# Blockwise product x·W by a seven-product (Strassen) scheme in place of the plain product

### What is the reference?

```python
Wh = jnp.matmul(h, W)                       # (32,512,1024) x (1024,1024), float32
Wh = Wh.reshape(B, N, H, F).transpose(0, 2, 1, 3)
Wh1 = jnp.matmul(Wh, a[:, :, :F, :])
Wh2 = jnp.matmul(Wh, a[:, :, F:, :])
e = jax.nn.leaky_relu(Wh1 + Wh2, negative_slope=ALPHA)
att = jnp.where((adj == 0)[:, None, :, :], NEG_INF, e)
att = jax.nn.softmax(att, axis=-1) * adj_weight[:, None, :, :]   # adj_weight is adj
h_prime = jnp.matmul(att, Wh)
...
return _layernorm(x + jax.nn.elu(h_prime), axis=-1)
```

### Which lines change?

Two row tiles (a "pair") of x, in two column blocks, and W in 2x2 blocks of 512x512 are multiplied by a seven-product scheme in place of eight block products. Combinations of the blocks of W are made once. For each pair GpSimd makes four sums of blocks of x (128x512 each), ScalarE rounds the seven left operands and VectorE subtracts their low parts. Products accumulate in PSUM; three times per pair ScalarE copies an intermediate sum to SBUF and VectorE adds it to a later one. The residual x is now added by a DMA that accumulates, issued by GpSimd, and no longer by VectorE. The batches are written out in full, without the hardware loop. The softmax is done in two halves of two tiles (before: three tiles and one), and the aggregation uses three banks of PSUM (before: two).

```diff
+P1, P2, P5, P6, P3, P7, P4 = range(7)
+STEPS = 7
+SLOTS = 3
+LEAD = 2
...
+        def place(m, p):
+            if p == P1:
+                return 0 if m == 0 else STEPS * m - 1
+            if p == P4:
+                return STEPS * m + (STEPS if m < PAIRS - 1 else STEPS - 1)
+            return STEPS * m + p
+        def x_operand(m, p):
+            return (x11[m % 2], x12, xq[0], xq[1], xq[0], x21, x22[m % 2])[p]
...
# TensorE
+            def product(m, p):
+                g = place(m, p)
+                slot = g % SLOTS
+                bank = (Y[m % 2], X, Z, Y[m % 2], Z, Y[m % 2], Y[m % 2])[p]
+                opens = p in (P1, P2, P5)
...
+                if p in (P6, P3, P7):
+                    pe.wait_ge(copied, 3 * m + p - P6 + 1)
+                if p == P4:
+                    pe.wait_ge(C_ready, 3 * m + C22 + 1)
+                pe.wait_ge(x_low_ready, g + 1)
+                for k in range(KH):
...
+                    nc.tensor.matmul(bank[:], high, W_high[:, p, k, :], start=(opens and k == 0), stop=False, ...)
+                    nc.tensor.matmul(bank[:], high, W_low[:, p, k, :], start=False, stop=False, ...)
+                    done = nc.tensor.matmul(bank[:], low, W_high[:, p, k, :], start=False, stop=(k == KH - 1), ...)
+                done.then_inc(step_done, 1)
...
# ScalarE
+            def keep(m, i):
+                act.wait_ge(step_done, place(m, (P1, P5, P6)[i]) + 1)
+                if m > 0:
+                    act.wait_ge(C_ready, 3 * (m - 1) + (C11, C22, C12)[i] + 1)
+                source = (Y[m % 2], Z, Y[m % 2])[i]
+                nc.scalar.activation(part[i][:], source[:], ACT.Copy).then_inc(copied, 1)
...
+                    act.wait_ge(C_ready, 3 * m + e + 1)
+                    source = (X, Z, U)[e]
+                    nc.scalar.activation(target, source[:], ACT.Copy).then_inc(Wh_high_ready, 1)
...
# VectorE
-            def add_x(m, b, t, place=exp_place):
-                dve.wait_ge(exp_ready, m + 1)
-                dve.wait_ge(x_loaded[t], 16 * (b + 1))
-                nc.vector.scalar_tensor_tensor(place[t], place[t], -1.0, x_tile[:, t, :],
-                                               ALU.add, ALU.add).then_inc(residual_ready, 1)
+            def finish_C(m, e):
+                if e == C11:
+                    dve.wait_ge(step_done, place(m, P2) + 1)
+                    dve.wait_ge(copied, 3 * m + 1)
+                    done = nc.vector.tensor_tensor(X[:], X[:], part[0][:], ALU.add)
+                elif e == C12:
+                    dve.wait_ge(step_done, place(m, P3) + 1)
+                    dve.wait_ge(copied, 3 * m + 3)
+                    done = nc.vector.tensor_tensor(Z[:], Z[:], part[2][:], ALU.add)
+                else:
+                    dve.wait_ge(step_done, place(m, P7) + 1)
...
+                    done = nc.vector.scalar_tensor_tensor(U[:], Y[m % 2][:], -1.0, part[1][:],
+                                                          ALU.mult, ALU.subtract)
+                done.then_inc(C_ready, 1)
...
+                    if s in (1, 4, 5):
+                        finish_C(m, (1, 4, 5).index(s))
+                    if s in (1, 4, 5):
+                        split_Wh(m, (1, 4, 5).index(s))
...
+                    split_x(2 * STEPS * b + i + 1 + LEAD)
...
# GpSimd
+            def sum_x(m, i):
...
+                    done = pool.tensor_tensor(xq[0][:], x21[:], x22[m % 2][:], ALU.add)
...
+                    done = pool.tensor_tensor(xq[1][:], xq[0][:], x11[m % 2][:], ALU.add)
...
+                    done = pool.tensor_tensor(xq[0][:], xq[1][:], x12[:], ALU.add)
...
+                    done = pool.tensor_tensor(x21[:], x21[:], x11[m % 2][:], ALU.add)
...
+            def add_x(n):
+                pool.wait_ge(exp_ready, n + 1)
+                pool.dma_start(elu_place(n), x_rows[n, :, :], accum_op=ALU.add).then_inc(x_added[n % T], 16)
```

More of the change, by code:

```diff
@@ new lines, in gat_layer @@
+        elu_last = at("elu_last", [P, T - 1, D], x_home)
+        adj_home = shared("adj_home", T * N * 4)
+        adjT = at("adjT", [P, T, N], adj_home, F32R)
+        a_pair = at("a_pair", [P, 2 * D], adj_home)
+        raw_home = shared("raw_home", T * N * 4)
+        adjT_raw = at("adjT_raw", [P, T, N], raw_home, I32)
+        adjT_low = at("adjT_low", [P, T, N], raw_home, F32R)
+        x11 = [sb(f"x11_{i}", [P, KH, P]) for i in range(2)]
+        x12 = sb("x12", [P, KH, P])
+        x21 = sb("x21", [P, KH, P])
@@ L64, in gat_layer @@
+        x22 = [sb(f"x22_{i}", [P, KH, P]) for i in range(2)]
+        xq = [sb(f"xq{i}", [P, KH, P]) for i in range(2)]
+        z = sb("z", [P, T, D])
+        elu_own = sb("elu_own", [P, D])
+        part = [sb(f"part{i}", [P, BANK]) for i in range(3)]
+        a_sum = sb("a_sum", [P, D])
+        adj_tile = sb("adj_tile", [P, N], I32)
         adj_sq_sum = sb("adj_sq_sum", [P, T])
@@ L146, in gat_layer, with adj_at_step, adj_at_tile, elu_place @@
         norm_ready = sem("norm_ready")
-        GROUPS = [(0, T - 1), (T - 1, T)]
-        AHEAD = [(0, 1), (2,), (3,), ()]
+        GROUPS = [(0, 2), (2, 4)]
         SOFTMAX_STEPS = 9
[L152 to L159, removed]
+        HALF_ORDER = (1, 0)
+        def place(m, p):
[4 more added lines that the diff above has]
+            return STEPS * m + p
+        PRODUCT_AT = {place(m, p): (m, p) for m in range(PAIRS) for p in range(STEPS)}
+        assert sorted(PRODUCT_AT) == list(range(PRODUCTS))
+        def x_operand(m, p):
+            return (x11[m % 2], x12, xq[0], xq[1], xq[0], x21, x22[m % 2])[p]
+        Q1, Q2, Q4, Q3 = range(4)
+        SUM_OF = {P5: Q1, P6: Q2, P3: Q4, P7: Q3}
+        C11, C12, C22, C21 = range(4)
+        BLOCKS = [(0, 0), (0, 1), (1, 1), (1, 0)]
+        def adj_at_step(b, i):
+            if b == 0 and i in (1, 2, 3, 4):
+                return ((0, i - 1),)
+            if b > 0 and i == 2:
+                return ((b, 3),)
+            if b + 1 < B and i == 12:
+                return ((b + 1, 0),)
+            return ()
+        def adj_at_tile(b, t):
+            return ((b + 1, 1 + t // 2),) if b + 1 < B and t in (0, 2) else ()
+        def elu_place(m):
+            if m // T == B - 1:
+                return (elu_last[:, 0, :], elu_last[:, 1, :], elu_last[:, 2, :], elu_own[:])[m % T]
+            return (elu_own[:], elu_guest[0][:], elu_guest[1][:], elu_own[:])[m % T]
         block = ctx.enter_context(nc.Block())
@@ L188, in _ @@
-            load_adjT(0, 0)
-            load_adj(0, 0)
[L190 to L196, removed]
-                for t in range(T):
[L198 to L219, removed]
@@ new lines, in store @@
+            def store(m):
+                sp.wait_ge(norm_ready, m + 1)
+                sp.dma_start(out_rows[m, :, :], z[:, m % T, :]).then_inc(out_stored[m % T], 16)
+            load_x11(0)
+            for j in range(2):
+                sp.dma_start(W_raw[:, 0, 2 * j:2 * j + 2, :], W_rows[:, 2 * j:2 * j + 2, 0:BANK])\
+                    .then_inc(W_loaded[j], 16)
+            load_x12(0)
+            load_W(2, W_raw[:, 3], KH, slice(0, BANK))
+            load_x21(0)
+            load_x22(0)
@@ new lines, in _, with next_adj @@
+            load_W(3, W_raw[:, 1], 0, slice(BANK, D))
+            load_W(4, z[:, 0:2, :].rearrange("p t (k c) -> p (t k) c", c=BANK), KH, slice(BANK, D))
+            sp.dma_start(a_pair[:], a_row.to_broadcast([P, 2 * D])).then_inc(a_loaded, 16)
+            load_x11(1)
+            load_x22(1)
+            load_adj(0, 0)
+            load_adjT(0)
+            def next_adj(looked_at):
+                for b, t in looked_at:
+                    if t < T - 1:
+                        load_adj(b, t + 1)
+                    elif b + 1 < B:
+                        load_adj(b + 1, 0)
@@ new lines, in _ @@
+            for b in range(B):
+                for i in range(2 * STEPS):
+                    m, s = 2 * b + i // STEPS, i % STEPS
+                    if i == 0 and b > 0:
+                        load_adjT(b)
+                    if s == 1 and m + 1 < PAIRS:
+                        sp.wait_ge(xq_ready, 4 * m + Q4 + 1)
+                        sp.wait_ge(x_low_ready, place(m, P2) + 1)
+                        load_x12(m + 1)
+                    if s == 2 and m + 2 < PAIRS:
+                        sp.wait_ge(xq_ready, 4 * m + Q3 + 1)
+                        sp.wait_ge(x_low_ready, place(m, P1) + 1)
+                        load_x11(m + 2)
+                    if s == 3 and m + 1 < PAIRS:
+                        sp.wait_ge(x_low_ready, place(m, P7) + 1)
+                        load_x21(m + 1)
+                    if s == 6 and m + 2 < PAIRS:
+                        sp.wait_ge(x_low_ready, place(m, P4) + 1)
+                        load_x22(m + 2)
+                    next_adj(adj_at_step(b, i))
+                    if i == (4 if b == 0 else 2):
+                        sp.wait_ge(wide_ready, b + 1)
```

(200 more changed lines are left out.)

604 lines of the change are left out of this document (315 added, 289 removed).

### Where does the old version spend its time?

One profiled execution on the slowest core, in us unless ns is written; L12 is line 12 of the kernel. 1 busy time (PEld: TensorE's weight loads), 2 busy tenths in 40 slices (PEclk: granted clock), 3 DMA queues, 4 the chain that ended last, 5 costly groups with the idle time before them and its releaser, 6 DMA issues.

```text
span 1888.6 us, 28011 instructions
## 1 busy us (share of the span) xinstructions
PE 1861.6 (99%) x8192; PEld 1540.3 (82%) x8192; DVE 1405.1 (74%) x2729; ACT 1006.8 (53%) x1481; POOL 285.8 (15%) x1033
## 2 busy tenths in 40 slices
PE   8999999999999999999999999999999999999996
PEld 6887888888888888888888888888888888888885
DVE  6677777777777777777777777777777777777776
ACT  4445555555555565555555555555556555555556
POOL 1111111111111111111111111111111111111112
PEclk9999999999999999999999999999999999999998
DMA  8234444345444444444444434443444444444422
GB/s 306 102 135 140 155 150 133 133 140 166 149 134 133 152 155 155 132 136 148 139 155 150 133 133 146 167 144 135 132 155 149 155 146 132 139 139 155 150 95 101
DMA packets 98085, 274.01 MB, mean 145 GB/s; under 512 B 14992, under 2 KB 14992, under 8 KB 97936
## 3 DMA queue, kind: packets, MB, share of 16 engines
q1 hardware_dynamic: 98064, 273.74, 43.8%
HBM read 206.57 MB, written 67.11 MB: 145 GB/s over the span
## 4 chain that ended last, share of the span: by engine, by line
PE 97%; DVE 1%; DMA 1%; ACT 1%; POOL 0%; issue 0%; SPq 0%; POOLq 0%; DVEq 0%
PE Wh_ps L234 24%; PE Wh_ps L236 24%; PE Wh_ps L235 24%; PE hp_ps L252 12%; PE hp_ps L254 12%; DMA z<-in_W 1%; DVE W_low L494 0%; POOL rstd L604 0%; POOL var_eps L602 0%; ACT z L314 0%; DVE xT_low L398 0%; ACT W_high L331 0%; DVE Wh_low L422 0%; DVE Wh_a L429 0%; DVE z L412 0%
## 5 line engine op out<-in xcount | busy, mean ns | idle before, releaser
L234 PE MATMUL Wh_ps<-W_high,xT_high 128*128 128x512 f32 x2048 | 797.8, 390 | 8.9 <-DVE xT_low L398 8.8
L236 PE MATMUL Wh_ps<-W_high,xT_low 128*128 128x512 f32 x2048 | 797.4, 389 | 0.0
L235 PE MATMUL Wh_ps<-W_low,xT_high 128*128 128x512 f32 x2048 | 797.4, 389 | 0.0
L234 PEld LDWEIGHTS Wh_ps<-W_high,xT_high 128*128 128x128 f32 x2048 | 385.0, 188 | 89.1 <-DVE xT_low L398 8.8
L235 PEld LDWEIGHTS Wh_ps<-W_low,xT_high 128*128 128x128 f32 x2048 | 385.1, 188 | 79.9
L236 PEld LDWEIGHTS Wh_ps<-W_high,xT_low 128*128 128x128 f32 x2048 | 384.9, 188 | 79.9
L252 PE MATMUL hp_ps<-Wh_high,adjT 128*128 128x512 f32 x1024 | 399.5, 390 | 1.9 <-DVE Wh_low L422 1.9
L254 PE MATMUL hp_ps<-Wh_low,adjT 128*128 128x512 f32 x1024 | 399.3, 390 | 0.0
L422 DVE TENSOR_TENSOR Wh_low<-Wh_ps,Wh_high 128x512 fp32r<-128x512 f32 x256 | 175.8, 687 | 279.3 <-ACT Wh_high L358 279.2
L486 DVE TENSOR_TENSOR z<-hp_ps,att_scale 128x512 f32<-128x512 f32 x256 | 177.0, 692 | 156.8 <-PE hp_ps L254 149.0
L320 ACT ACTIVATE elu_neg<-z,minus_mean 128x1024 f32<-128x1024 f32 x126 | 144.9, 1150 | 264.0 <-DVE minus_mean L416 264.0
(11 more groups left out here) (60 smaller groups left out, 1196.1 us busy)
## 6 DMA issues: line engine op xcount, KB each, us to landing
xT_tile<-in_xT SPq DMA_DIRECT2D x128, 512.0 KB, 5.1
x_tile<-in_x SPq DMA_DIRECT2D x128, 512.0 KB, 3.3
out<-z SPq DMA_DIRECT2D x128, 512.0 KB, 4.2
adjT_tile<-in_adjT SPq DMA_DIRECT2D x128, 256.0 KB, 3.8
adj_tile<-in_adj SPq DMA_DIRECT2D x128, 256.0 KB, 3.0
z<-in_W SPq DMA_DIRECT2D x8, 512.0 KB, 5.4
elu_neg<-in_a SPq DMA_DIRECT2D x1, 1024.0 KB, 8.3
wide_line<-wide_rows SPq DMA_DIRECT2D x32, 0.5 KB, 2.5
```

Of the source, the lines that this page charges most:

```text
L234: nc.tensor.matmul(bank[:], high, W_high[:, k, cols], start=(k == 0), stop=False)
L235: nc.tensor.matmul(bank[:], high, W_low[:, k, cols], start=False, stop=False)
L236: return nc.tensor.matmul(bank[:], low, W_high[:, k, cols], start=False, stop=(k == K - 1))
```

### What were the times without the change?

| | before |
|---|---|
| median of 3 runs | 1890.95 us (1890.81 to 1891.54) |
| the profiled execution, its own time | 1890.36 us |
| its span in the trace | 1888.6 us |
| TensorE matmul busy | 1861.6 us, 99%, 8192 matmuls |
| VectorE busy | 1405.1 us, 74% |
| ScalarE busy | 1006.8 us, 53% |
| GpSimd busy | 285.8 us, 15% |
| mean granted TensorE clock | 0.996 |

### What happened to the run time?

Change in run time: +9.8%.

The changed kernel takes 2075.55 us (2073.32 to 2076.27, 4 runs) beside 1890.88 us of the kernel before on the same chip: 1.098 times as long, 95% interval 1.096 to 1.100. The change costs 185 us where TensorE's shorter list of matmuls alone would have given 174 us back.

The account below looks back on a forecast made before the run. VectorE, hand in hand with ScalarE, was to become the bound: about 58.2 us a batch plus perhaps 0.5 of jitter, 1880 us for 32 batches, plus ends of 27 and some 10, likeliest 1915 us; 8 in 10 between 1785 and 2000.

Parts of the forecast that it names:

- The saving on TensorE: x·W matmuls of a row-tile pair fall from 96 to 84; TensorE needs 52.7 us a batch, 174 us less overall.
- The work of VectorE: VectorE's busy time per batch rises from 43.9 to about 48.2 us through low parts and sums of partial products.
- The sum from single operations: VectorE's 43.9 us a batch, plus 4.7, 4.1 and 0.3, less 4.9 for the adds of x: about 48.2.
- the prediction's sum: Batch time: VectorE's work, its waits for ScalarE and TensorE, about 58.2 us, plus perhaps 0.5 of ScalarE jitter.
- a risk without a price: GpSimd's 128x512 sums, priced by no row, could come late or disturb VectorE; named on the slow side.
- The hand-overs: Behind each finished block of Wh VectorE waits for ScalarE's copy, 0.59 us and a handover, eight times a batch: +5.5 us.
- the 4.5 estimated: Per batch, VectorE's waits after the aggregation and before the second block, and TensorE's wait at the last product: 4.5 us.
- TensorE's wait at the last product of the batch: TensorE waits there for a low part and bank from VectorE, which is some 4 us behind.
- The ends: Outside the batches, 27 us before; some 10 us longer by combinations of W and the DMA that adds x.
- The direction: Whole kernel: slower than before, chance 0.58.
- The other side: Semaphore slack suffices and VectorE's waits overlap; a batch takes about 55 us, the kernel 1795 us; chance of faster 0.37.

Follow-up runs that it names:

- the first experiments: Edits of the changed kernel: GpSimd's sums cut, 1949.89 us; low part of x in hand-overs, 1987.11; sums on VectorE, 2082.67; low parts for two columns, 1988.99.

### Why was the prediction wrong in its time and right in its direction?

**The main cause.** The seven-product scheme took 24 matmuls, 5.4 us, off TensorE's batch and put its last product of each pair at the end of a chain through VectorE and ScalarE, both of which work in program order. In the second pair of a batch that chain is late. TensorE waited 134.8 us for VectorE's sum U (the third finished block of Wh), 46.4 us for low parts of x, 30.2 us for ScalarE's copies, and a batch went from 58.0 to 62.8 us. Three things in this chain were taken away from the changed kernel, each by itself: the standing still of VectorE behind GpSimd's sums of x (these cut to one column: 2075.6 to 1949.9 us), VectorE's idleness while ScalarE rounds a finished block (a low part of x put there: to 1987.1), and the exponents ahead of U (made two steps later: to 2032.8). The first is the largest single cost, 126 us. All three together gave 1848.0 us, below the kernel before.

**The saving on TensorE: right in its count, not in its rate.** 52.7 us a batch at 0.227 us a matmul was forecast for TensorE alone. The count is there (7424), but the matmuls took 0.244 us of busy time each, 123 us more over all. Of this about 73 us are the halved clock, 65 of them behind the 4 us waits, and some 26 are the way of counting: at each of the 158 breaks in the stream the last matmul counts with its full 0.39 us and not with 0.23. The remaining 24 us were not taken apart. TensorE's idle time rose by 235 us, from 27 to 262. Together the 358 us are the 174 us of gain that was lost and the 184 us by which the span grew.

**The work of VectorE: right without GpSimd.** The sum from single operations was 48.2 us busy a batch. With GpSimd's sums cut to one column it was 1566.7 / 32 = 49.0 us, and that kernel's batch of 58.9 us is close to the 58.7 us that the prediction's sum gave. This is the step that failed: the prediction named GpSimd's sums as a risk without a price and entered them as zero. They made VectorE's operations longer by 1696.2 - 1566.7 = 130 us (4.0 us a batch) and cost 126 us of time. They did not come late: ScalarE waited for them 1.0 us in all. In the steady stretch VectorE's batch is 52.2 us busy and 10.6 idle with the sums, 48.4 busy and 10.5 idle without, so the standing still passed into the time one to one. The trace shows the mechanism: an exponent step of 0.20 us takes 1.31 us when a sum on GpSimd started 0.03 us earlier, and ends just behind that sum. The operations hit read two operands from SBUF, or are one exponent step (L704) with one; multiplications and head sums that read PSUM kept their durations (700 and 683 ns).

The Trainium skill, SBUF — State Buffer, section "SBUF: two separate sides", says that VectorE and GpSimd share one pair of SBUF ports by an exclusive lock for the whole instruction, which a VectorE operation with two SBUF inputs or in a two-port mode needs. The trace agrees for the operations with two SBUF operands, and in that they ended after the sum on GpSimd; whether the exponent step with one operand ran in a two-port mode, no row shows. The Trainium skill, GPSIMD Engine Reference, section "Performance versus the Vector engine", gives an add of 2048 float32 elements a partition on GpSimd 1.96 times VectorE's time; here, with 512, it is 1319 / 684 = 1.93 for the shortest of the four sums and 1944 / 684 = 2.84 for the longest, by their means.

**The hand-overs: right in kind, a little too large.** Eight waits of about 0.7 us a batch were forecast (5.5 us); there were six of 0.70 us (133.5 us over 192 waits, 4.2 us a batch), as the fourth block's copy was made while VectorE had other work. Filling them with a low part of x gave 88 us. That the batch without blocking came out within 0.2 us of the forecast is partly luck: the 1.3 us too much here is made up by 2.0 us a batch of waits for ScalarE's high parts of x and squares of the adjacency (27.3 and 36.6 us), which the sum did not have, while VectorE's waits for TensorE took some 3.2 us a batch of the 4.5 estimated.

**TensorE's wait at the last product of the batch: right.** It was seen that VectorE would be some 4 us behind there; the trace has a wait of some 4 us for U in every batch. What was not entered is that the granted clock then fell to half, which cost 2.0 us a batch.

**The ends: mis-sized.** 10 us more were forecast; it is 30. At the start TensorE waits 7.9, 3.9, 3.0, 12.3 and 1.9 us for operands in the first 49 us, where the kernel before waits once, 8.8 us; the combinations of W on GpSimd alone take 6.6 and 5.5 us. At the end each added x is a transfer in the chain (a wait of 7.9 us and one of 4.3).

**The sum.** Against 1915 us the kernel took 2075.6: about 131 us are 4.1 us a batch over 58.7, near the 126 that the blocking costs, and 26 us are the ends (63 in place of 37). The direction was not luck: with the blocking gone the kernel still took 1949.9 us, slower than before. The other side, a batch of 55 us with enough slack in the semaphores, was reached (55.5 us) only with all three burdens gone, the blocking, the idle hand-overs and the exponents ahead of U.

**What fell in the study.** That VectorE's total work binds was the theory of the first experiments and is wrong in that form. With the low parts of x made for two columns only, 237 us less of its busy time gave 87 us; with low parts of x put into the hand-overs, 37 us more went with a gain of 88; and 130 us less blocking gave 126. Moving the exponents gave 43 us with the same operations, but it took 49 us of blocking away too, and TensorE's idle time stayed (262 to 259 us) while its busy time fell by 42 as the clock kept up; how much of it is order, blocking or clock is open. Why the blocked operations convert so well is not settled either. With GpSimd's sums cut, TensorE's waits for low parts of x fell from 46.4 to 11.4 us and those for U from 134.8 to 95.6, so the blocked operations do stand ahead of what TensorE waits for; but GpSimd itself also gets free earlier. Both ways may play.

### What carries over to other kernels?

A scheme that saves matmuls pays only if the sums it adds can be made off TensorE's way: count, for the product that waits last, what each in-order engine has ahead of its operand, not the engines' busy shares. Work moved to GpSimd isn't free for VectorE when both read SBUF: here eight sums of 128x512 a batch cost VectorE 4.0 us, a third of their own length, so enter up to their full length where they meet its chain. Put independent work between an operation and the one that waits for another engine's answer to it. When TensorE has a long wait in every round, count the slow clock behind it as well.

### What did the runs show of the hardware?

- A sum of two 128x512 float32 tiles in SBUF took 1319 to 1944 ns on GpSimd and 684 to 688 ns on VectorE. Against it, VectorE's operations with SBUF operands stood still: 718 in place of 201 ns, 534 in place of 181 ns, 926 in place of 690 ns on average.
- It goes both ways: with the low parts of x made for two columns only, GpSimd's `shift`, one column, took 0.19 us in the median and 1.13 us where it met VectorE's residual sum.
- One TensorE wait of 4.0 us was followed by a granted clock of 0.50 from 1025 to 1028 us; twelve matmuls took 4.4 in place of 2.7 us. Waits of about 1 us earlier in the same batch left the clock at 1.00. With the exponents two steps later the longest waits of a batch were 1.7 and 2.5 us (1000 to 1062 us), and the clock stood at 0.50 for 80 us of the whole span in place of 204.
